# First scores of the attention stage shared with VectorE, last rows in a tile of their own, and fewer TensorE fillers

## What was changed

For the first graph VectorE lays the slope on three chunks instead of two, two of them placed between the last step before the root and the wait for it; GpSimd makes one sum and scores chunks 2 and 0, VectorE scores chunks 1 and 3. The rows of `Wh` for the last graph go to `wh_last`, a part of `hidT`, once that part has been read for the last time. The first residual sum of the last layer goes from GpSimd to VectorE. Three groups of fillers are three matmuls shorter each.

```diff
+        wh_last = hidT[:, 0, :]
+        OPENING = (2, 1, 0, 3)
@@ DMA queue
-                if more > 0:
+                if isinstance(t, int) and t == B - 2:
+                    sp.wait_ge(s_aC, 2 * (B - 1) + 1)
+                    sp.dma_start(wh_last, wh_dram[B - 1]).then_inc(s_whx, 16)
+                elif more > 0:
@@ GpSimd
             leaky_sum(0, 0, 2)
             root_of_variance(C, s_on, VAR2)
-            leaky_sum(0, 1, 3)
             pool.wait_ge(s_st2, 1)
-            for i, c in enumerate(TURNS[0:2]):
-                score(0, i, c)
+            score(0, 0, 2)
+            score(0, 2, 0)
@@
-                if has(s + 3):
+                if has(s + 3) and s + 3 > 0:
                     layer_sum(s + 3)
@@ ScalarE
+            def normed_opening():
+                act.wait_ge(s_ebcC, 16)
+                leaky_parts(0, 0, 2, LR[:, 0, :], s_lC)
+                normed(0, 0, 0, s_lC)
+                normed(0, 0, 1, s_lC)
+                normed(0, 0, 3, s_lC, 2)
@@
-            normed_all(0, 0)
+            normed_opening()
             normed_all(1, 1)
@@ VectorE
             dve.scalar_tensor_tensor(out=ml[:], in0=be1, scalar=SLOPE, in1=ml[:], op0=ALU.mult,
                                      op1=ALU.add).then_inc(s_ml, 1)
+            for c in range(2):
+                dve.wait_ge(s_lC, 3 + c)
+                leaky(c, s_mC)
             dve.wait_ge(s_pw, 2)
@@
-            for c in range(2):
-                third_leaky(0, c)
-                dve.wait_ge(s_mC, c + 1)
-                dve.wait_ge(s_st2, 1)
+            def opening_score(c):
                 dve.tensor_scalar(zT[:, c, :], LT[:, c, :], c2[:, c:c + 1], d2[:, c:c + 1],
                                   ALU.mult, ALU.add).then_inc(s_zd, 1)
+
+            dve.wait_ge(s_adj2, 16 * EARLY)
+            dve.wait_ge(s_st2, 1)
+            dve.wait_ge(s_mC, 2)
+            opening_score(1)
+            dve.wait_ge(s_lC, LB)
+            leaky(3, s_m0)
+            dve.wait_ge(s_m0, 1)
+            opening_score(3)
@@
+            def first_sum():
+                dve.wait_ge(s_elu, 1)
+                dve.wait_ge(s_xl[0], 16)
+                dve.tensor_tensor(posi[0], posi[0], x2f[0], ALU.add).then_inc(s_sum, 1)
@@ TensorE
-            keep_awake(bank[2], 28)
+            keep_awake(bank[2], 25)
@@
-                for i, k in enumerate(TURNS):
+                for i, k in enumerate(OPENING if first else TURNS):
@@
-                    ins = mm(bank[7][:], whk[:, c, :], PA[c], c == 0, c == C - 1)
+                    ins = mm(bank[7][:], tok(wh_last)[:, c, :] if last else whk[:, c, :], PA[c], c == 0, c == C - 1)
@@
-            keep_awake(bank[3], 27)
+            keep_awake(bank[3], 24)
@@
                 if s == 0:
-                    keep_awake(bank[3], 6)
+                    keep_awake(bank[3], 3)
```

More of the change, by code:

```diff
@@ L412, in build @@
         s_mC = sem("s_mC")
+        s_m0 = sem("s_m0")
         s_st2 = sem("s_st2")
@@ L415, in build @@
         s_whl = sem("s_whl")
+        s_whx = sem("s_whx")
         s_lC = sem("s_lC")
@@ L848, in leaky_sum @@
                 pool.wait_ge(s_lC, LB * t + 2 * (i + 1))
-                pool.tensor_tensor(LT[:, c, :], LT[:, c, :], LR[:, c - 2, :], ALU.add).then_inc(s_aC, 1)
+                done = 2 if isinstance(t, int) and t == 0 else 1
+                pool.tensor_tensor(LT[:, c, :], LT[:, c, :], LR[:, c - 2, :], ALU.add).then_inc(s_aC, done)
             def score(t, i, c):
@@ L875, in layer_sum @@
             def layer_sum(b):
+                if b == 1:
+                    pool.wait_ge(s_sum, 1)
                 pool.wait_ge(s_elu, 2 * b + 1)
@@ L1021, in _, with normed @@
                                scale=-1.0 / D).then_inc(s_l3m, 1)
-            def normed(b, p, c, s):
+            def normed(b, p, c, s, n=1):
                 act.activation(LT[:, c, :], ebc[p][:], ACT.Identity, bias=tt1[:, b, c:c + 1],
-                               scale=s1[:, c:c + 1]).then_inc(s, 1)
+                               scale=s1[:, c:c + 1]).then_inc(s, n)
             act.wait_ge(s_ps, STAT1)
@@ L1059, in normed_all @@
                 for i, c in enumerate(TURNS):
-                    if isinstance(b, int) and b == 1 and i > 1:
-                        act.wait_ge(s_zd, i - 1)
+                    if isinstance(b, int) and b == 1 and c % 2 == 0:
+                        act.wait_ge(s_z, 1 if c == 2 else 2)
                     elif isinstance(b, int) and b == 1:
-                        act.wait_ge(s_z, i + 1)
-                    elif not (isinstance(b, int) and b == 0):
+                        act.wait_ge(s_zd, 1 if c == 1 else 2)
+                    else:
                         act.wait_ge(s_z, C * (b - 1) + i - 1)
@@ L1509, in _, with leaky @@
                 sums_kept(g)
+            def leaky(c, done):
+                dve.scalar_tensor_tensor(out=LT[:, c, :], in0=LT[:, c, :], scalar=SLOPE, in1=LT[:, c, :],
+                                         op0=ALU.mult, op1=ALU.max).then_inc(done, 1)
             dve.wait_ge(s_R, 2 * (B // GROUP))
@@ L1541, in _ @@
             s2.end()
-            def leaky(c, done):
-                dve.scalar_tensor_tensor(out=LT[:, c, :], in0=LT[:, c, :], scalar=SLOPE, in1=LT[:, c, :],
-                                         op0=ALU.mult, op1=ALU.max).then_inc(done, 1)
             def third_leaky(t, c):
@@ L1596, in third @@
                     masked(t, c)
-            dve.wait_ge(s_adj2, 16 * EARLY)
-            for c in range(2):
-                third_leaky(0, c)
-                dve.wait_ge(s_mC, c + 1)
-                dve.wait_ge(s_st2, 1)
+            def opening_score(c):
                 dve.tensor_scalar(zT[:, c, :], LT[:, c, :], c2[:, c:c + 1], d2[:, c:c + 1],
                                   ALU.mult, ALU.add).then_inc(s_zd, 1)
+            dve.wait_ge(s_adj2, 16 * EARLY)
[6 more added lines that the diff above has]
+            opening_score(3)
             third(0, True, False, False)
@@ L1694, in slot @@
                     weights(s - 1)
+                if s + 2 == 0:
+                    first_sum()
                 if has(s + 2):
@@ L1981, in third_turn @@
                     pe.wait_ge(s_ex, C * t)
-                for i, k in enumerate(TURNS):
+                for i, k in enumerate(OPENING if first else TURNS):
                     if not first:
                         pe.wait_ge(s_z, C * t + i - 1)
-                    elif i > 1:
-                        pe.wait_ge(s_zd, i - 1)
                     else:
-                        pe.wait_ge(s_z, i + 1)
+                        pe.wait_ge(s_zd if i % 2 else s_z, i // 2 + 1)
                     for c in range(C):
@@ L2014, in third_product @@
             def third_product(t, first, last=False):
-                pe.wait_ge(s_whl, 16 * (t + 1))
+                if last:
+                    pe.wait_ge(s_whx, 16)
+                else:
+                    pe.wait_ge(s_whl, 16 * (t + 1))
                 if not first:
```

## The program it belongs to

```python
def third(h, adj, W, a1, a2, g1, b1, g2, b2, g3, b3):     # _bn: batch norm over all but the last axis
    Wh = einsum('bnf,of->bno', h, W)
    att = (Wh @ a1)[:, :, None] + (Wh @ a2)[:, None, :]
    att = _bn(att, g1, b1)
    att = where(att >= 0, att, 0.2 * att)
    att = softmax(_bn(att, g2, b2), axis=2) * adj
    return elu(_bn(einsum('bij,bjo->bio', att, Wh), g3, b3))

def fourth(hidden, mask, W_w, W_b, a_w, a_b):
    h = einsum('bnd,ed->bne', hidden, W_w) + W_b
    u = mask * exp((h @ a1)[:, :, None] + (h @ a2)[:, None, :] + a_b[0])
    return einsum('bnm,bmd->bnd', u / sum(u, axis=2), h)

x = layernorm(x + third(x, adj, ...))
x = layernorm(x + fourth(x, adj, ...))
```

## Where the time went without the edit

| What | Value |
|---|---|
| Median of 3 runs | 806.86 us (805.59 to 808.46) |
| Profiled execution | 804.98 us, span 803.1 us |
| TensorE busy | 97% of the span |
| VectorE, ScalarE, GpSimd busy | 78%, 58%, 52% |
| TensorE's share of the chain that ended last | 86% |
| Mean granted TensorE clock of the span | 0.992 of full speed |
| Granted clock, 562.7 to 565.0 us | 1.00 |
| Granted clock, 565.0 to 567.8 us | 0.55 |
| Granted clock, 692 to 698 us | 1.00 |

### Profiler output for the unedited kernel

How to read it: one execution, slowest core, us unless ns; L and a number is a source line. 1 busy time by engine, 2 the same in 40 slices (tenths; PEclk the granted TensorE clock), 3 DMA queues, 4 the chain that set the end, 5 groups by cost and what they waited for, 6 DMA issues and landing times.

```text
span 803.1 us, 15607 instructions
## 1 busy us (share of the span) xinstructions
PE 777.5 (97%) x4629; PEld 623.2 (78%) x4629; DVE 627.5 (78%) x1859; ACT 461.9 (58%) x909; POOL 418.9 (52%) x505
## 2 busy tenths in 40 slices
PE   9899999999999999999999998989999999999995
PEld 7779889888788788798798787868767767666662
DVE  4768768769768768768768777597899999578995
ACT  2354454454454544444454454257999997488883
POOL 1454445345336335345344344261877776259996
PEclk9999999999999999999999999999999999999998
DMA  8021130230230230230330300063524334334422
GB/s 277 13 78 53 55 105 34 70 104 24 81 104 13 91 104 9 95 104 0 104 98 7 104 26 1 27 231 119 191 92 117 99 97 144 96 103 133 143 79 67
DMA packets 50867, 70.20 MB, mean 87 GB/s; under 512 B 3793, under 2 KB 22033, under 8 KB 50705
## 3 DMA queue, kind: packets, MB, share of 16 engines
q1 hardware_dynamic: 50400, 69.65, 26.5%
q10 hardware_dynamic: 432, 0.15, 0.1%
HBM read 52.98 MB, written 16.81 MB: 87 GB/s over the span
## 4 chain that ended last, share of the span: by engine, by line
PE 86%; POOL 4%; issue 3%; DVE 3%; ACT 1%; DMA 1%; POOLq 0%; SPq 0%; DVEq 0%; ACTq 0%
PE bank L1719 28%; PE bank L1723 11%; PE bank L1724 11%; PE bank L1725 11%; PE wide L1719 6%; PE bank L1990 3%; PE wide L1725 2%; PE wide L1724 2%; PE wide L1723 2%; PE bank L1729 2%; PE bank L2003 2%; PE wide L1729 2%; PE wide L2003 1%; POOL zT L858 1%; PE wide L1836 1%
## 5 line engine op out<-in xcount | busy, mean ns | idle before, releaser
L1723 PE MATMUL bank<-c_hi,conv_hi 128*128 128x256 f32 x416 | 122.9, 296 | 1.2 <-POOL c_lo L738 1.2
L1724 PE MATMUL bank<-c_lo,conv_hi 128*128 128x256 f32 x416 | 117.2, 282 | 0.0
L1725 PE MATMUL bank<-c_hi,conv_lo 128*128 128x256 f32 x416 | 117.1, 281 | 0.0
L744 POOL TENSOR_TENSOR AT_lo<-AT,AT_hi 128x512 fp32r<-128x512 f32 x64 | 82.1, 1306 | 66.7 <-ACT AT_hi L936 66.7
L1723 PEld LDWEIGHTS bank<-c_hi,conv_hi 128*128 128x128 f32 x416 | 78.7, 189 | 8.3 <-issue 7.7
L1724 PEld LDWEIGHTS bank<-c_lo,conv_hi 128*128 128x128 f32 x416 | 78.7, 189 | 0.7
L1725 PEld LDWEIGHTS bank<-c_hi,conv_lo 128*128 128x128 f32 x416 | 78.7, 189 | 0.0
L858 POOL TENSOR_SCALAR zT<-AT,c,d 128x512 f32<-128x512 f32 x62 | 55.2, 895 | 23.3 <-PE bank L1990 12.9
L1371 DVE SCALAR_TENSOR_TENSOR nT<-trT,ghT 128x512 f32<-128x512 f32 x16 | 11.1, 691 | 71.1 <-ACT trT L991 71.1
L727 POOL TENSOR_TENSOR x_lo<-x1T,x_hi 128x512 fp32r<-128x512 f32 x16 | 21.4, 1338 | 79.0 <-ACT x1T L932 79.0
L1719 PE MATMUL bank<-adj,xk 128*128 (+1 forms) x128 | 57.9, 594 | 0.6 <-DMA adj<-adj_t 0.6
(11 more groups left out here) (383 smaller groups left out, 2300.8 us busy)
## 6 DMA issues: line engine op xcount, KB each, us to landing
adj<-adj_t SPq DMA_DIRECT2D x23, 1024.0 KB, 7.0
xk<-x_tok SPq DMA_DIRECT2D x16, 256.0 KB, 2.7
xT<-x_fm SPq DMA_DIRECT2D x16, 256.0 KB, 3.0
x_dram<-c1w SPq DMA_DIRECT2D x16, 256.0 KB, 2.0
wh_dram<-whk SPq DMA_DIRECT2D x16, 256.0 KB, 2.1
ebc<-ei_dram SPq DMA_DIRECT2D x16, 256.0 KB, 3.3
whk<-wh_dram SPq DMA_DIRECT2D x16, 256.0 KB, 2.6
hp_dram<-nT SPq DMA_DIRECT2D x16, 256.0 KB, 2.0
```

The lines of the kernel that those rows point to most:

```text
L744: pool.tensor_tensor(ATp[1][:, c, :], AT[:, c, :], ATp[0][:, c, :].bitcast(F32), ALU.subtract).then_inc(s_al, 1)
L1723: pe.matmul(out_, w[0], x[0], start=start, stop=False)
L1724: pe.matmul(out_, w[0], x[1], start=False, stop=False)
L1725: return pe.matmul(out_, w[1], x[0], start=False, stop=stop)
```

## A guess before measuring

TensorE was taken as packed between three places where it waits, so shorter waits should reach the end. Terms 0.1 + 0.75 + 0.6 + 0.6 = 2.05 us gave 804.8 us, range 803.2 to 806.4.

## On the chip

The kernel needs nearly the same time, 0.23% less.

The changed kernel takes 803.31 us (median of 22 runs, 800.97 to 805.03), the kernel before, run 22 times in all, 804.85 us. The ratio is 0.9977, with a 95% interval of 0.9967 to 0.9988. Of 804.85 us that is 1.85 us less, somewhere between 1.0 and 2.7 us: small, but clear of zero.

What follows compares the result with a forecast made beforehand.

Steps and rivals of the forecast that it cites:

- the opening: Opening of the third stage: earlier transposes and exponentials, nearly all given back at the broadcast ScalarE waits for; 0.1 us counted.
- The last rows: Third stage's last product: rows loaded early into their own tile remove TensorE's wait of 0.74 us; 0.75 us counted.
- The first sum: Start of the last layer: VectorE needs some 0.7 us instead of GpSimd's 1.27, ScalarE's exponential then bounds; 0.6 us.
- The fillers: Ahead of the last layer's first product: half of twelve filler passes (1.58 us) gone, product starts about 0.6 us earlier.
- The group ahead of the last layer: Among the other fillers, which were said to end before what they wait for; no gain counted.
- The rival: Strongest way to the other side: VectorE's three slopes delay the score's factors; no own chance given, slower overall 0.07.
- The other: Shorter fillers drop the granted clock to 0.55 at the last layer's start: about 3 us, ending at 808; slower overall 0.07.

Runs made afterwards that it cites:

- run 22: Not a run's label: the kernel before, without the change, was run 22 times in all; its median is 804.85 us.

## Looking back

### Why the prediction came near in its sum and failed in the opening

**The sum.** Forecast were 2.05 us less, 0.25%, and 804.8 us. The measured ratio of 0.9977 makes it 1.85 us less, and the time of 803.31 us lies just inside the range of 803.2 to 806.4. "Same" was given more chance (0.51) than "faster" (0.42); the gain of 0.23% is small, but its interval leaves out no change. The forecast time started from a median of three runs, 806.86 us, where 22 runs gave 804.85: that error of 2.0 us is larger than the whole gain. That the sum came so near is partly luck: the opening was counted at next to nothing for a reason that did not hold, and in the pair of profiles its lead was lost to a wait that the prediction did not name.

**The main cause** of the gain is three short waits of TensorE behind the attention loop that became shorter: 0.78 us at the last product, 0.58 us at the last layer's first sum and 0.49 us by shorter fillers ahead of its first product. They add to 1.85 us; that the ratio gives the same figure is chance, as its interval is 1.0 to 2.7 us. Each was undone in a run, and each came back alone in its own stretch: with the last rows loaded behind the previous product as before, that stretch grew from 13.50 to 14.20 us; with the sum on GpSimd from 2.40 to 2.97 us; with the longer fillers from 9.09 to 9.57 us. The 95 us behind them are the same in all eight traces within 0.1 us, as TensorE is packed there.

**The last rows** were forecast at 0.75 us, the wait of 0.74 us that the trace showed, and brought 0.78. Nothing stood behind that wait, as forecast.

**The first sum** was forecast at 0.6 us and brought 0.58: VectorE takes 0.69 us where GpSimd took 1.27, and then ScalarE's exponential is what ends last, 0.10 us ahead of the output. The Trainium skill, in "GPSIMD Engine Reference", section "Engine selection", calls GpSimd about twice as slow as VectorE for elementwise operations with two inputs; this trace agrees, 1.27 to 0.69 us.

**The fillers** ahead of the last layer's first product were forecast at 0.6 us and brought 0.49. The mis-sized term is ScalarE's first weighing, the scaled rows that the product needs first. It was taken as 0.38 us, a quarter of the 1.50 us of four weighings, but these overlap, and one alone took 0.46 us. In the kernel before it ended at 703.98 us, 0.54 us ahead of the product's first weight load at 704.52. With half of the twelve filler passes gone, that load follows the weighing's end by 0.05 us (703.68 and 703.73 in the changed kernel), so no more than 0.49 us could be had. The group ahead of the last layer moved nothing, as forecast: with 27 instead of 24 the first transposes came after the same 2.40 us. The group in the opening was put back only together with the old opening, so what it does alone is not shown.

**The opening is the step that failed.** It was said that its gain would be given back nearly whole, to 0.1 us, because ScalarE's next work waits for a broadcast that lands no earlier, and the exponentials behind that are what TensorE waits for. The first half holds: counted from the last copy of sums the first row maximum came 2.22 us earlier, the first exponential 0.68 us, and the broadcast only 0.08 us; ScalarE's wait grew from 0.40 to 1.02 us. The second half was misread from a wait of 0.29 us on TensorE: the changed kernel shows the same 0.29 us at the same place and puts it down to issue. What held TensorE there in the kernel before was its own product. In the changed kernel that product started 0.99 us earlier (574.83 and 574.85 us, counted from the copies), and the transposes behind it came 0.46 us earlier (578.70 and 579.25); only there do the exponentials hold TensorE. With the broadcast alone queued earlier in the kernel before, the third graph came no earlier (26.74 us). With the old opening put back the third and fifteenth graphs (from the copy to their first row maximum) came 0.46 and 0.47 us later, as before; with the broadcast queued ahead of the four megabytes of adjacency the lead was 0.98 us at the third graph and 0.99 us at the fifteenth. In "DMA: Bandwidth & Descriptors", section "Queues, rings and completion order", the Trainium skill states that each DMA engine takes the descriptors of a ring in order; the traces agree: the broadcast lands in time when queued first, and 11.1 us after its issue when queued behind.

**The clock of the opening was counted at nothing.** The prediction saw the granted clock fall to 0.55 in the old opening and gave its return no term. In three traces of the old opening it fell, to 0.54, 0.55 and 0.69, and the third graph came 26.74 us after the copy; in a fourth it stayed at 1.00, and the third graph came at 26.43. With the new opening it was 1.00 in all four traces. So about 0.31 us of the lead goes with the clock, by one trace only.

**A second wait was not seen.** Near the end of the loop ScalarE waits for the last graph's broadcast, which is queued behind four loads for the last layer. That wait was most likely 1.15 us in the profile of the kernel before, which names a score of GpSimd for it, and it was 1.67 us in that of the changed one; it took back the lead that stood at 0.47 us at the fifteenth graph. With that broadcast queued first, and the clock of the opening at 1.00 in both traces, the new opening reached the last graph 0.43 us ahead of the old.

**What stays open** is how much of the opening's lead is in the measured 1.85 us. At the fifteenth graph the new opening led the old by 0.47 to 0.75 us where the old had lost the clock, and by 0.14 to 0.42 us where it had not. At the last graph, with its broadcast queued behind the loads, the old opening stood at 126.07 and 126.47 us and the new at 126.11 and 125.72. The interval of the ratio (1.0 to 2.7 us) holds the three waits alone as well as with all of that, and the kernel with the old opening put back was no slower (ratio 0.9965). The wait for the last broadcast ran from 1.15 to 1.67 us in six traces; why it differs was not tried.

**The rival** that VectorE's slopes delay the factors was partly true. GpSimd's root took 1.50 us beside them instead of 1.04, and the factors came 0.55 us earlier instead of the 1.07 us that VectorE's multiplication lost before. The other, a fallen clock at the start of the last layer, did not occur: the granted clock was 1.00 from 692 to 698 us. No run shows its price of about 3 us.

### What to carry to other kernels

A wait of TensorE that the trace ends with one other engine or one transfer, in a stretch where nothing else is late, is worth its full length if TensorE is packed from there to the end. Where two things end together, a row names only the later one; ask what the engine itself was still doing before the gain is written off. A quarter of a group's time is not the length of one of four that overlap; read a single one. And when effects are smaller than the spread of the runs, count from an event ahead of the change, compare the granted clock on both sides of it, and undo the parts in stretches of their own.

### What the runs showed of the hardware beyond that

Busy times and clock of the opening, for the changed kernel, then for the changed kernel with the old opening put back, then for the same with the last broadcast queued first and the longer fillers of the last layer too (the view by windows: stretch, its length, busy time and count of TensorE, its weight loads, VectorE, ScalarE, GpSimd, granted clock, DMA share, GB/s):

```profile
565.97:568.77 2.80, 2.80 (x27) 2.75 (x25) 2.80 (x5) 2.80 (x5) 2.70 (x3) 1.00 1.00 383
```

```profile
563.29:566.09 2.80, 2.68 (x17) 2.68 (x18) 1.68 (x4) 2.80 (x5) 1.90 (x3) 0.69 1.04 399
```

```profile
563.76:566.56 2.80, 2.70 (x24) 2.70 (x25) 1.78 (x4) 2.80 (x5) 2.31 (x4) 1.00 1.02 380
```

All three windows begin 9.8 us after ScalarE's last copy of sums, the event just ahead of the change from which the times are counted. In the kernel before TensorE had waited 0.93 and 0.78 us just before that stretch, and there the granted clock is 0.55: for most of it the lower of the two levels, 1.2 instead of 2.4 GHz. In the third window's trace it had waited 0.92 and 0.78 us, and the clock is 1.00. The same code with about the same waits thus did or did not lose the clock.

VectorE's multiplication of 128x4 elements took 1.23 us while GpSimd added two tiles (both end between 561.9 and 562.0 us in the kernel before), and 0.16 us when GpSimd had nothing to do. The four traces of the old opening have 1.23 or 1.24 us, the four of the new one 0.16 or 0.17. An operation that is off the path on GpSimd can so hold one of VectorE that is on it.
